# Two heads share 32 rows of the value product's bank, and the bucket row is made in an FFN bank

## What was changed

Head pairs share 32 rows of aux_bank, 16 rows each. The value weights are ordered so that the heads of an even and of an odd quad come to lie in alternate halves; v_pad holds them with a pitch that puts an odd quad's values 16 columns further, with zeros in the other half. The products of an odd quad are added to those of the even quad before it, with no clearing between them. Copy, transposition and division are made once for two quads, after the odd one. The bucket row moves from aux_bank to f_bank 1 and from slot 42 to slot 36, ahead of the first gate product, which waits for its copy. Some slots of other steps move by one to three. The host reorders the heads of the query and value weights and tiles the value bias four times; hunks that only declare sizes or renumber a wait are left out.

```diff
@@ -40,6 +40,10 @@
 QUADS = H // 4
 TILES = H * ST
 QT = 4 * ST
+PAIRS = QUADS // 2
+HALF_W = 16
+PAD_PITCH = (H // 2) * 32 + HALF_W
+ROW_BANK = 1
 PARTS = 3
 ROTATED = 2 * PARTS - 1
 KROWS = PARTS * PARTS * DH
@@ -54,9 +58,9 @@
 
 GATE_SLOTS = (43, 44, 49, 50)
 UP_SLOTS = (47, 48, 51, 52)
-FIRST_HIDDEN_SLOTS = (57, 57, 58, 60, 62, 62, 64, 64, 65, 67, 70, 73, 74, 74, 75, 75)
+FIRST_HIDDEN_SLOTS = (57, 57, 58, 60, 62, 62, 64, 64, 65, 67, 70, 73, 74, 74, 74, 75)
 SECOND_HIDDEN_SLOTS = (81, 81, 82, 82, 82, 82, 86, 88, 88, 88, 91, 91, 92, 95, 95, 98)
-SILU_SLOTS = (41, 47)
+SILU_SLOTS = (42, 47)
 MULTIPLY_SLOTS = (47, 47, 52, 52)
 OUTPUT_SLOTS = (102, 104, 105, 105)
 FIRST_GELU_SLOTS = (65, 70)
@@ -86,26 +90,26 @@
 XNT_SLOT = 58
 Q_COPY_SLOT = 57
 Q_SLOT = 60
-Q_HIGH_SLOT = 56
+Q_HIGH_SLOT = 57
 
 V_SLOT = 32
 V_ADD_SLOT = 32
 Q_REST_SLOT = 61
-PROJ_SLOT = 26
+PROJ_SLOT = 25
 BITS_SLOT = 26
 Q_MIDDLE_SLOT = 59
 BCOL_SLOT = 28
 BCOL_COPY_SLOT = 28
 Q_LOW_SLOT = 62
-ROW_SLOT = 42
-ROW_COPY_SLOT = 37
+ROW_SLOT = 36
+ROW_COPY_SLOT = 35
 
 ATT_STATS_SLOT = 24
 ATT_MOMENTS_SLOT = 25
 ATT_PREPARE_SLOT = 27
 ATT_RSTD_SLOT = 24
 ATT_NORM_SLOT = 28
-RESIDUAL_SLOT = 31
+RESIDUAL_SLOT = 28
 Y1_STATS_SLOT = 32
 Y1_MOMENTS_SLOT = 33
 Y1_PREPARE_SLOT = 35
@@ -355,6 +359,14 @@
                 return [(i - 1, quad + QUADS)]
             return []
 
+        def pairs_at(i, k, lag, attend, feed):
+
+            return [(b, quad // 2) for b, quad in quads_at(i, k, lag, attend, feed) if quad % 2]
+
+        def row_bank(p):
+
+            return f_bank[ROW_BANK] if begun(p) else f_bank[2]
+
         def query_at(i, k, query):
 
             steps = []
@@ -540,23 +552,23 @@
 
                     if quad == 0 and project:
                         pe.wait_ge(v_added, b + 2)
-                    elif quad == 1 and project:
-                        pe.wait_ge(brow_done, b + 2)
                     elif quad == 2 and query:
                         pe.wait_ge(q_part_steps, 4 * (b + 3))
-                    elif begun(b) or quad:
-                        pe.wait_ge(att_done, b * QUADS + quad)
+                    elif quad % 2 == 0 and (begun(b) or quad):
+                        pe.wait_ge(att_done, b * PAIRS + quad // 2)
 
                     pe.wait_ge(probs_done, b * (TILES // 2) + (quad + 1) * QT // 2)
+                values = v_pad[:, b % 2].rearrange("p r n -> p (r n)")
                 for hh in range(4):
-                    last = nc.tensor.matmul(aux_bank[hh * VW:(hh + 1) * VW, :], v_pad[:, b % 2, j, quad * 4 + hh, :],
-                                            logits[:, ring(b, quad * QT + hh * ST + j), :], start=(j == 0),
-                                            stop=(j == ST - 1))
+                    first = 2 * PAD_PITCH * j + (PAD_PITCH - HALF_W) * (quad % 2) + VW * (quad // 2 * 4 + hh)
+                    last = nc.tensor.matmul(aux_bank[hh * VW:(hh + 1) * VW, :], values[:, first:first + VW],
+                                            logits[:, ring(b, quad * QT + hh * ST + j), :], start=(j == 0 and quad % 2 == 0),
+                                            stop=(j == ST - 1 and quad % 2 == 1))
                 if j == ST - 1:
                     last.then_inc(pv_psum, 1)
 
-            def transpose_output(b, quad):
-                pe.wait_ge(oT_done, b * QUADS + quad + 1)
+            def transpose_output(b, pair):
+                pe.wait_ge(oT_done, b * PAIRS + pair + 1)
                 for t in range(ST):
                     last = nc.tensor.transpose(aux_bank[:, t * P:(t + 1) * P], oT[:, t * P:(t + 1) * P], ident[:])
                 last.then_inc(o_psum, 1)
@@ -602,12 +614,14 @@
                                                 start=True, stop=True)
                     last.then_inc(v_psum, 1)
                 if k == ROW_SLOT:
-                    if attend:
-
-                        pe.wait_ge(att_done, (p - 1) * QUADS + 1)
+                    if p > 2:
+
+                        pe.wait_ge(h2_done, (p - 2) * HT)
+                    if not attend:
+                        pe.wait_ge(weights_made, 2)
                     else:
-                        pe.wait_ge(weights_made, 2)
-                    nc.tensor.matmul(projection_bank(p, 2)[0:H, :], weights16[:], bitsT[:], start=True,
+                        pe.wait_ge(bits_done, p + 1)
+                    nc.tensor.matmul(row_bank(p)[0:H, :], weights16[:], bitsT[:], start=True,
                                      stop=True).then_inc(brow_psum, 1)
                     if not begun(p):
 
@@ -627,6 +641,9 @@
                     if slot == GATE_SLOTS[j]:
                         if j == 0:
                             pe.wait_ge(ynT_done, f + 1)
+                            if f + 3 <= BATCH:
+
+                                pe.wait_ge(brow_done, f + 3)
                         if j == 1 and finish:
 
                             pe.wait_ge(ffn_done, f)
@@ -790,19 +807,19 @@
                         last = nc.vector.bn_aggr(mv[:, t, :], stats[:, t, :])
                     last.then_inc(mv_done, 1)
 
-            def output_step(b, quad, step):
-                o4 = aux_bank[:].rearrange("p (t h w) -> p t h w", t=ST, w=VW)
+            def output_step(b, pair, step):
+                o8 = aux_bank[:].rearrange("p (t h w) -> p t h w", t=ST, w=HALF_W)
                 if step == 0:
-                    dve.wait_ge(o_psum, b * QUADS + quad + 1)
-                    nc.vector.reciprocal(rden[:].unsqueeze(3), o4[:, :, :, DH:DH + 1]).then_inc(rden_done, 1)
+                    dve.wait_ge(o_psum, b * PAIRS + pair + 1)
+                    nc.vector.reciprocal(rden[:].unsqueeze(3), o8[:, :, :, DH:DH + 1]).then_inc(rden_done, 1)
                 else:
-                    dve.wait_ge(rden_done, b * QUADS + quad + 1)
-                    if quad == 0 and b:
+                    dve.wait_ge(rden_done, b * PAIRS + pair + 1)
+                    if pair == 0 and b:
 
                         dve.wait_ge(normed_done, b)
                     nc.vector.tensor_tensor(
-                        att[:, :, quad * 4 * DH:(quad + 1) * 4 * DH].rearrange("p t (h d) -> p t h d", d=DH),
-                        o4[:, :, :, 0:DH], rden[:].unsqueeze(3).broadcast_to([P, ST, 4, DH]),
+                        att[:, :, pair * 8 * DH:(pair + 1) * 8 * DH].rearrange("p t (h d) -> p t h d", d=DH),
+                        o8[:, :, :, 0:DH], rden[:].unsqueeze(3).broadcast_to([P, ST, 8, DH]),
                         ALU.mult).then_inc(att_done, 1)
 
             def query_step(p, k):
@@ -835,10 +852,11 @@
                         dve.wait_ge(v_pad_clear, 2)
 
                         dve.wait_ge(projection_in, 16 * PROJECTION_DMAS)
-                    nc.vector.tensor_tensor(v_pad[:, p % 2, :, :, 0:DH],
-                                            projection_bank(p, 1)[:].rearrange("p (t h d) -> p t h d", t=ST, d=DH),
-                                            bv_sb[:].rearrange("p (h d) -> p h d", d=DH).unsqueeze(1).broadcast_to([P, ST, H, DH]),
-                                            ALU.add).then_inc(v_added, 1)
+                    nc.vector.tensor_tensor(
+                        v_pad[:, p % 2, :, 0:PAD_PITCH - HALF_W].rearrange("p r (h w) -> p r h w", w=VW)[:, :, :, 0:DH],
+                        projection_bank(p, 1)[:].rearrange("p (r h d) -> p r h d", r=2 * ST, d=DH),
+                        bv_sb[:].rearrange("p (r h d) -> p r h d", r=2 * ST, d=DH),
+                        ALU.add).then_inc(v_added, 1)
                 if k == BITS_SLOT:
                     dve.wait_ge(proj_psum, p + 1)
                     if begun(p):
@@ -1011,11 +1030,11 @@
                                                 scale=rstd[:, t:t + 1])
                 last.then_inc(done, 1)
 
-            def copy_output(b, quad):
-                act.wait_ge(pv_psum, b * QUADS + quad + 1)
-
-                if begun(b) or quad:
-                    act.wait_ge(o_psum, b * QUADS + quad)
+            def copy_output(b, pair):
+                act.wait_ge(pv_psum, b * QUADS + 2 * pair + 2)
+
+                if begun(b) or pair:
+                    act.wait_ge(o_psum, b * PAIRS + pair)
                 nc.scalar.copy(oT[:], aux_bank[:]).then_inc(oT_done, 1)
 
             def query_step(p, k):
@@ -1060,9 +1079,9 @@
                         act.wait_ge(row_written, 16 * p)
                     whole = SEQ // RUN
                     nc.scalar.copy(brow16[:, 0:whole, 0:RUN],
-                                   projection_bank(p, 2)[0:H, 0:whole * RUN].rearrange("h (r n) -> h r n", r=whole))
+                                   row_bank(p)[0:H, 0:whole * RUN].rearrange("h (r n) -> h r n", r=whole))
                     nc.scalar.copy(brow16[:, whole, 0:SEQ - whole * RUN],
-                                   projection_bank(p, 2)[0:H, whole * RUN:SEQ]).then_inc(brow_done, 1)
+                                   row_bank(p)[0:H, whole * RUN:SEQ]).then_inc(brow_done, 1)
                     if not begun(p):
 
```

(39 more changed lines are left out.)

## The computation

```python
# x: (16, 512, 128) float32; H = 16 heads of Dh = 8, NH = 6 hyperplanes, NB = 64
def _L0_attn_ref(x, Wq, bq, Wv, bv, hyperplanes):
    q = (x @ Wq.T + bq).reshape(B, S, H, Dh)
    v = (x @ Wv.T + bv).reshape(B, S, H, Dh)
    qa = jnp.concatenate([q, jnp.ones((B, S, H, 1), q.dtype)], axis=-1)
    proj = jnp.einsum('bshe,en->bshn', qa, hyperplanes)
    bits = (proj >= 0).astype(jnp.int32)
    buckets = jnp.einsum('bshn,n->bsh', bits, 2 ** jnp.arange(NH, dtype=jnp.int32))
    b_hs = buckets.transpose(0, 2, 1)
    q = q.transpose(0, 2, 1, 3)
    v = v.transpose(0, 2, 1, 3)
    scores = jnp.einsum('bhsd,bhtd->bhst', q, q) / jnp.sqrt(jnp.float32(E))
    same = (b_hs[:, :, :, None] == b_hs[:, :, None, :]).astype(scores.dtype)
    coeff = NB - 2 + same
    attn = jax.nn.softmax(scores * coeff, axis=-1)
    out = jnp.einsum('bhst,bhtd->bhsd', attn, v)
    return out.transpose(0, 2, 1, 3).reshape(B, S, E)

def _L0_ffn_ref(x, ...):            # 128 -> 512 -> 512 -> 512 -> 128
    h = silu(_tlin(x, w1_w, w1_s)) * _tlin(x, w2_w, w2_s)
    h = gelu(_tlin(h, h1_w, h1_s))
    h = gelu(_tlin(h, h2_w, h2_s))
    return _tlin(h, w3_w, w3_s)

x = x + _layernorm(_L0_attn_ref(_layernorm(x), ...))
x = x + _layernorm(_L0_ffn_ref(_layernorm(x), ...))
```

## Where the time went without the edit

| | before |
|---|---|
| measured time, median of 3 | 1417.64 us |
| time of the profiled execution | 1414.98 us |
| its span | 1412.9 us |
| busy: TensorE, VectorE, ScalarE, GpSimd | 1239.0, 1228.3, 1086.0, 1241.7 us |
| GpSimd subtraction L943, 128 of them | 8914 ns each |
| ScalarE copy L1019, 64 of them | 582 ns each |
| TensorE transpose L561, 256 of them | 273 ns each, median |
| score tiles of VectorE between 400 and 1200 us | 629 |

### One profiled run, no edit

How to read it: one execution, slowest core, us unless ns; L and a number is a source line. 1 busy time by engine, 2 the same in 40 slices (tenths; PEclk the granted TensorE clock), 3 DMA queues, 4 the chain that set the end, 5 groups by cost and what they waited for, 6 DMA issues and landing times. The chain is left out here.

```text
span 1412.9 us, 19983 instructions
## 1 busy us (share of the span) xinstructions
PE 1239.0 (88%) x5430; PEld 525.6 (37%) x5522; DVE 1228.3 (87%) x4013; ACT 1086.0 (77%) x1477; POOL 1241.7 (88%) x275
## 2 busy tenths in 40 slices
PE   4656899998989899998999999898999889898997
PEld 1211334343433434334343433434343333433343
DVE  5988999999999999999999999999999899989420
ACT  2353778879797987979788797979789797878852
POOL 2789999999999999999999999999998999999810
PEclk9877899999999999999999999999999999999999
DMA  4645444453545354354534544354444435442100
GB/s 112 186 119 150 106 123 125 118 149 94 150 118 149 95 138 135 111 135 123 143 99 126 149 112 134 113 154 111 124 127 117 141 102 143 118 131 86 53 8 8
DMA packets 89472, 167.20 MB, mean 118 GB/s; under 512 B 18192, under 2 KB 54288, under 8 KB 89360
## 3 DMA queue, kind: packets, MB, share of 16 engines
q1 hardware_dynamic: 89252, 165.62, 42.1%
q10 hardware_dynamic: 108, 0.30, 0.1%
HBM read 150.39 MB, written 15.47 MB: 117 GB/s over the span
## 5 line engine op out<-in xcount | busy, mean ns | idle before, releaser
L943 POOL TENSOR_TENSOR logits<-max_row,logits 128x4096 f32<-128x4096 f32 x128 | 1139.2, 8914 | 44.1 <-DMA max_row<-max_scratch 42.1
L776 DVE CUSTOM_DVE_ANT_0 logits<-s_bank,coeff 128x512 f32<-128x512 f32 x1024 | 691.6, 676 | 0.0
L999 ACT ACTIVATE logits<-logits 128x1024 f32<-128x1024 f32 x512 | 508.8, 1048 | 50.4 <-POOL logits L943 49.2
L726 DVE TENSOR_SCALAR coeff<-brow,bcol 128x516 bf16<-128x516 bf16 x1024 | 480.0, 469 | 68.2 <-PE s_bank L532 46.7
L532 PE MATMUL s_bank<-mov_stack,stat_stack 128*128 128x512 bf16 x932 | 329.9, 395 | 54.9 <-DVE rowmax L776 45.8
L552 PE MATMUL aux_bank<-logits,v_pad 128*32 128x512 f32 x2048 | 252.5, 611 | 37.9 <-ACT logits L999 30.2
L664 PE MATMUL f_bank<-hid_a,h_sb 128*128 128x512 f32 x512 | 246.4, 593 | 0.9 <-DVE hid_a L865 0.8
L674 PE MATMUL f_bank<-hid_b,h_sb 128*128 128x512 f32 x512 | 241.7, 598 | 3.6 <-ACT hid_b L1114 3.6
L532 PEld LDWEIGHTS s_bank<-mov_stack,stat_stack 128*128 128x128 bf16 x1024 | 99.5, 99 | 354.3 <-DVE rowmax L776 218.3
L1019 ACT COPY oT<-aux_bank 128x512 f32<-128x512 f32 x64 | 37.2, 582 | 157.4 <-PE aux_bank L552 150.3
L674 PEld LDWEIGHTS f_bank<-hid_b,h_sb 128*128 128x128 f32 x512 | 96.8, 192 | 89.3 <-issue 78.2
(11 more groups left out here) (105 smaller groups left out, 961.7 us busy)
## 6 DMA issues: line engine op xcount, KB each, us to landing
max_row<-max_scratch SPq DMA_DIRECT2D x128, 512.0 KB, 4.1
brow<-bucket_scratch SPq DMA_DIRECT2D x63, 522.0 KB, 6.4
mov_stack<-q_scratch SPq DMA_DIRECT2D x192, 96.0 KB
stat_stack<-q_scratch SPq DMA_DIRECT2D x189, 96.0 KB
max_scratch<-rowmax_T SPq DMA_DIRECT2D x512, 1.0 KB
q_scratch<-q_parts SPq DMA_DIRECT2D x16, 384.0 KB, 6.4
x_in<-in_x SPq DMA_DIRECT2D x16, 256.0 KB, 4.3
q_scratch<-q_parts SPq DMA_DIRECT2D x16, 256.0 KB, 7.0
```

Of the source, the lines that this page charges most:

```text
L726: nc.vector.tensor_scalar(coeff[:, k % 3, :].rearrange("p (r n) -> p r n", r=ROW_RUNS), brow[:, h // 4 % 2, h % 4, :, 0:RUN], bcol[:, b % ...
L776: nc.vector.tensor_tensor_reduce(out=logits[:, ring(b, k), :], in0=tile_bank(k)[:], in1=coeff[:, k % 3, 0:SEQ], scale=float(E) ** -0.5, sc ...
L943: nc.gpsimd.tensor_tensor(tiles, max_row[:, m % 2].unsqueeze(2).broadcast_to([P, GROUP, ST, SEQ]), tiles, ALU.subtract).then_inc(below_max ...
L999: nc.scalar.activation(logits[:, first:first + 2, :], logits[:, first:first + 2, :], ACT.Exp, scale=-1.0).then_inc(probs_done, 1)
```

## Expected

VectorE was taken to set the pace, with GpSimd close behind. Savings of 0.3, 0.4 and 0.4 us made 1.1 us for each of 15 sequences, 16 us; two thirds counted, 11 us, gave 1406 us, between 1395 and 1417.

## Timing with the edit

Run time stayed within half a per cent, down by 0.44%.

Over 22 runs of each kernel the median went from 1419.06 to 1411.28 us. The ratio, that of the means, is 0.9956, with a 95% interval of 0.9942 to 0.9970: the kernel became 0.44% or about 6 us faster, roughly half of what was forecast (the medians alone differ by 7.8 us). The profiled execution after took 1411.3 us, with a span of 1409.4 us.

The account below looks back on a forecast made before the run.

Parts of the forecast that it names:

- it costs little: Bucket row in f_bank 1: waits for the second GELU, ahead of an output product waiting for the same GELU; little cost.
- The sum of 1.1 us for each sequence: Savings on VectorE from open divisions, reciprocal waits and score waits together: 1.1 us for each of 15 sequences, 16 us.
- Halved waits for transpositions save 0.4 us: VectorE's wait ahead of the reciprocal: half of it goes, 0.4 us for a sequence.
- Divisions in the open save 0.3 us: VectorE's reciprocals grow little, products go from an estimated 0.2 to 0.3 us with twice the elements: 0.3 us less per sequence.
- grow little: VectorE's two remaining reciprocals for each sequence: expected to take little longer after the merging.
- TensorE's lost transposes let VectorE wait 0.4 us less for scores: TensorE loses eight transposes, some 1.2 us, and two stops for the copy; of VectorE's 2.4 us, 0.4 counted.
- VectorE sets the pace, and GpSimd takes a third of the gain back: Steady part: VectorE the limit, GpSimd close behind, busy some 77.6 us of 81.4; two thirds of the gain counted, 11 us.
- ScalarE isn't the slowest, so its savings count for nothing: ScalarE loses two copies and about half of its 8.3 us of waiting for value products, but isn't the slowest.

## Afterwards

### Why the prediction was right in its direction and wrong in its size

The forecast was 1406 us, 11.6 us faster than 1417.64; over the runs of both kernels the change gave 6 us (ratio 0.9956). The time of 1411.28 us lies in the range of 1395 to 1417 us, and the direction held. The reason given for it did not, so that the right direction is in part luck: the gain came from a part of the change to which the prediction gave none, and the part that should have brought it shows no gain of its own in time.

**The main cause of the measured gain** is that two casts of the bucket row, 0.42 and 0.28 us, left their place in ScalarE's queue ahead of the copy of the transposed layer norm (ynT). The FFN's first products wait for that copy, and behind them in TensorE's order the next score tile, for which VectorE waits. Without the casts that stretch of ScalarE's queue takes 0.95 us for 1.46. With the row's product and casts moved alone, and copies, transpositions and divisions as before, the kernel took 0.9955 of the time before. With the whole change but the casts put back to their old place it took 0.9995 (0.9976 to 1.0015). The prediction said of the row part that it costs little, and gave it no gain at all. It looked only at the product's wait for the second GELU, and not at what stood behind the casts on ScalarE.

**The sum of 1.1 us for each sequence** was that of the merging: divisions, their waits, and waits for scores. This is the term that failed by most. In the tiles where the merged work stands only 0.22 us of it came, before GpSimd took anything back. The next three steps are its parts.

**Halved waits for transpositions save 0.4 us.** This held: VectorE's wait ahead of the reciprocal fell from 8.6 to 4.4 us over 800 us, 0.4 for each sequence.

**Divisions in the open save 0.3 us.** Hardly any of it came. The tiles with the even divisions lost 0.98 us and those with the odd ones grew by 0.48, so 0.50 came in all, and 0.4 of that is the halved wait. At score tiles 38 and 39, where VectorE did not wait for transpositions, a small division less saved 0.26 us; at 54 and 55 a larger one for a small one cost 0.23. The product was sized well (420 ns for 285). The reciprocal was not: "grow little" was 358 ns for 255, because its time follows the elements at 6.4 ns each. The Trainium skill, "VectorE: DVE Perf Modes", section "First, the fixed hardware budget", says that the reciprocal is an iterative divide with a repeat count of 8; the trace agrees that an element is dear, at 6.4 ns against 1.05 ns for one of the product, about six times.

**TensorE's lost transposes let VectorE wait 0.4 us less for scores.** This failed too, with the sign: at the score tiles 10 and 11 the earlier VectorE ran into TensorE's hidden products and waited 0.28 us more; moving a hidden product to its old slot only moved that wait by a tile. The wait for scores over 800 us did fall, from 24.0 to 19.4 us, but with the casts put back it is 23.0:

```profile
L743 DVE TENSOR_SCALAR coeff<-brow,bcol 128x516 bf16<-128x516 bf16 x628 | 296.3, 472 | 37.8 <-PE s_bank L544 23.0 <-remote 10.9
```

So most of the fall belongs to the casts.

**VectorE sets the pace, and GpSimd takes a third of the gain back.** The first half failed. With the subtraction on GpSimd an eighth shorter (7.8 for 8.9 us) and VectorE's work as it was, the kernel fell from 0.9956 to 0.9715 of the time before, and VectorE's wait for scores behind the FFN's first products, in score tile 43 of 64, vanished: the tile took 1.00 us for 1.52. That wait hung on a chain that starts at a GpSimd subtraction and runs over ScalarE's layer norm, TensorE's transposes, ScalarE's ynT copy and TensorE's first FFN products. What VectorE saves ahead of such a wait can make the wait longer instead of the kernel shorter. With half of each division left out its division tiles became 0.45 us shorter for a sequence, and the sequence 0.06 us on the mean, 0.14 by the tiles' medians, in one trace each. The time was 0.9939 of that before, where 0.991 was expected if all of it came through. How large GpSimd's share is, a third or more, no run settles.

**ScalarE isn't the slowest, so its savings count for nothing.** Its 37 us less of waiting for value products came to 31 us more of waiting for GpSimd, which bears that out. But its queue carried the link that gave the gain. A total for an engine says nothing of the order within its queue. The Trainium skill, "PSUM — Partial Sum Buffer", section "Engine vs sequencer instructions", says that the queues of ScalarE, VectorE and GpSimd are strictly first in, first out. The trace agrees: in the kernel with the late casts they run at 647.10 us, between an exponential and the ynT copy, though their product was made 8 us earlier.

What stays open is how much the merging is worth by itself in time. With the casts put back and all the rest of the change in place, 0.9995, with 0.9976 to 1.0015, allows 2 or 3 us either way, and the 0.22 us left in its own tiles would be 3.5 us if nothing took it back. The small moves of other steps, by one to three slots, were not run apart from it. How much of what VectorE saves GpSimd's chain takes is shown by the tiles only: with the subtraction shortened, half a division less gave 0.0020 in time where it had given 0.0017, so that pair of runs did not tell the theories apart by their times.

### What to carry to other kernels

Here two engines were both busy for nearly nine tenths, and work taken from one could be lost again at its next wait. So find the tiles at which the busy engine does wait, and follow the chain behind each back over the queues before counting a saving. In an in-order queue a short operation that nobody needs soon can stand ahead of one that everybody waits for; two casts that held the queue for 0.5 us, moved by two slots, gave 0.4% here, while half of all copies, transpositions and divisions gave nothing that the times could resolve. A saving should be followed tile by tile: the sum over a kernel hid a gain of 0.98 us, two losses of 0.48 and 0.28, and a gain of 0.30 from elsewhere.

### What the hardware showed unexpectedly

A reciprocal on VectorE took 178 ns for 4 elements, 255 for 16 and 358 for 32 in each partition, so 6.4 ns for one more element (the one of 4 elements reads SBUF, the others PSUM), while a product with two inputs took 1.05 ns for one more (285 to 420 ns for 128 more). The rows of the reciprocal of 4 elements are alike before and after:

```profile
L895 DVE RECIPROCAL end_rstd<-end_std 128x4 f32<-128x4 f32 x10 | 1.8, 178 | 7.9 <-ACT end_std L1100 7.9
```

GpSimd's subtraction took 1091 ns less for 512 fewer elements, 2.1 ns each (8918 and 7827 ns for 4096 and 3584); by these two points a fixed part of some 0.2 us would be left, an estimate. Adding to what stands in PSUM cost the value products nothing that shows: before, one in four clears its rows, after, one in eight, and the mean is 598 ns in both kernels between 400 and 1200 us.
